# Convolution read from PSUM, a rotary attention with its queues reordered, and a strain attention whose rows VectorE collects

## The chip, the cores and the metric

One NeuronCore of one Trainium2 chip runs the whole program. The metric is the device time of one launch in microseconds; a kernel's time is the median of its runs. Five engines work side by side, each with an in-order queue: TensorE (PE, its weight loads PEld), VectorE (DVE), ScalarE (ACT), GpSimd (POOL) and SyncE (SP, which here issues transfers). They meet through semaphores. TensorE's clock has two levels, 1.2 and 2.4 GHz; the profile gives the granted share (1.00 is 2.4 GHz throughout, 0.50 is 1.2 GHz throughout).

## The reference

A stack of four layers on a residual stream of 4 batches x 1024 positions x 128 channels. Each layer normalizes the stream and adds two branches to it. Three of the branches matter here:

- **L0 attention, a gated delta rule.** q, k and v are projections of x, each followed by a causal depthwise convolution of four taps and silu. q and k are divided by their L2 norms per head (8 heads of 128), and a recurrence over positions with a decay and a step size per head follows. Its output is gated, normalized and projected.
- **L2 attention, a strain attention.** Each position looks at the 64 positions up to itself. Per head, the difference of two feature vectors is taken, a GELU is applied, and two dot products give a bond logit and a damage value; logit - 10 sigmoid(damage) goes through a softmax, which weighs the values of the window.
- **L3 attention, a rotary attention.** One head of 128 channels with an interleaved rotary embedding:

```
Q = rope_rotate(x @ Wq + bq);  K = rope_rotate(x @ Wk + bk);  V = x @ Wv + bv
A = causal(Q K^T / sqrt(C));  out = softmax(A) @ V @ Wo + bo
```

## The kernel before

Channels lie on the 128 partitions, positions on the free axis. Each branch is a function that opens a block and writes out, engine by engine, the order of that engine's work; nothing plans it, and the only links between engines are semaphore counts. The stages run one after another, so that what one stage saves the whole saves.

**`delta_rule` (L2344), front part, once per batch.** For each of 18 features (8 heads of q, 8 of k, 2 x 128 channels of v) PE projects two blocks of 512 positions into PSUM banks 0 and 1 (L2589). ACT copies each block into the SBUF tile `raw` behind three zero columns (L2688), and writes the first tap into `acc` (L2692). DVE adds the three other taps, each a scalar_tensor_tensor over 1024 positions with `raw` shifted and `acc` (L2849), and every tap waits for the one before it. ACT applies silu into `qkT` or `vT` (L2680). For q and k POOL squares the result in two halves (L2442), and PE adds up the squares of a head into one row of banks 6 and 7 with a one-hot weight (`norms`, L2581: one matmul of 128 rows per half, three features behind the projection). Behind the 18 features ACT copies both banks out (L2713), PE turns them (8 transposes, L2618), ACT takes a square root (L2715), and DVE refines it; then the recurrence over chunks of 128 begins. A batch starts when the one before has ended.

**`strain_attention` (L1939).** 4 batches x 4 groups of heads, and 64 window slots to a group. Slot o: DVE, or POOL for slots 2, 5 and 7 of every eight, subtracts (L2000) into one of eight buffers `soft`; ACT applies the GELU (L2185); PE reduces each pair of slots into `p_l` (L2123), which frees the buffers. Eight slots make a fold. ACT copies a fold's 128x512 result into `rows` (`collect_rows`, L2163), after the fourth GELU of the next fold; PE turns it back (`turn_back`, L2060, after the second pair of that next fold), and DVE spreads it into `raw` two folds behind (`collect`, L2216). Once a group DVE forms shifted logits (`shifts`, six pieces from slot 24 on), ACT exponentiates them (`exponential`, L2174, after slot 33 of the next group), SP writes the weights to memory in a skewed layout and reads them back as a band (L2029, L2033), PE turns the bands from slot 53 on (`weigh`, L2083) and DVE copies them (L2249).

**`rotary_attention` (L1761).** A loop over 4 batches on each engine. PE projects q and k, plain and swapped, for 512 positions into the four banks of `p_s` (L1820); DVE rotates them (L1891 to L1896); the same for the other half; then the values (L1827, L1901); then 8 row tiles j of 128 queries. For tile j: PE scores and mask (L1837, L1839), DVE maximum and its negative (L1909, L1912), ACT exponential with a sum (L1863), DVE reciprocal and scaling (L1916, L1918), PE transposes (L1802), DVE copies (`move`, L1882), PE weighs the values (L1810), ACT copies (L1869). Last come two output projections (L1848) and two additions to the stream (L1924). DVE's order in step j decides the overlap:

```
highest(j)  ->  weights(j-1): reciprocal, scale  ->  move(j-1), which waits for the transposes of j-1
```

Of the kernel before, what the change touches and what calls it, by code (L numbers as in the profile page):

```python
# [14 lines left out]
ACT = mybir.ActivationFunctionType  # L15
# [1745 lines left out]
def rotary_attention(core):  # L1761
# [4 lines left out]
    with st.ctx:  # L1766
# [11 lines left out]
         out_t_s, y_s, out_s) = (st.sem(n) for n in (  # L1778
             "x", "proj", "chain", "rotated", "turn", "moved", "score", "top", "ntop", "exp", "inv", "norm",
             "pv", "out_t", "y", "out"))  # L1780
        table_s = st.sem("table", ahead=False)
        block = st.block()
        groups = [(j, g) for j in range(QT) for g in range(1 if j < 4 else 2)]
        first_group = {j: 2 + groups.index((j, 0)) for j in range(QT)}
# [7 lines left out]
        def _(pe):  # L1792
            pe.wait_ge(core.arrived["L3"], 16)
            done = AHEAD

            def transposes(b, j):
                pe.wait_ge(norm_s, b * QT + (done + j + 1))
                for g in range(1 if j < 4 else 2):
                    n = first_group[j] + g
                    pe.wait_ge(moved_s, b * turns + (done + n - 1))  # L1800
# [5 lines left out]
            def weigh(b, j):  # L1806
                pe.wait_ge(moved_s, b * turns + (done + first_group[j] + (1 if j < 4 else 2)))
                pe.wait_ge(out_t_s, b * QT + (done + j))
# [5 lines left out]
            with pe.Fori(0, NB) as b:  # L1814
                pe.wait_ge(x_s, b + (done + 1))
                pe.wait_ge(exp_s, b * QT + done)
                for u in range(2):
                    pe.wait_ge(rotated_s, b * 4 + (done + 2 * u))
                    for n, name in enumerate(("L3_Wq", "L3_Wqs", "L3_Wk", "L3_Wks")):
                        last = nc.tensor.matmul(p_four[:, n, :], core.w(name), x[:, u * BLK:(u + 1) * BLK], start=True,  # L1820
                                                stop=True)
                    last.then_inc(proj_s, 1)
                for u in range(2):
                    pe.wait_ge(moved_s, b * turns + (done + u))
                    for t in range(4):
                        tile = u * 4 + t
                        last = nc.tensor.matmul(p_t[:, u, t * P:(t + 1) * P], x[:, tile * P:(tile + 1) * P],  # L1827
                                                core.w("L3_Wv"), start=True, stop=True)
                    last.then_inc(turn_s, 1)
                pe.wait_ge(rotated_s, b * 4 + (done + 4))  # L1830
                for j in range(QT + 2):
                    if j < QT:
                        wide = (j + 1) * P
                        pe.wait_ge(exp_s, b * QT + (done + j - 1))
# [6 lines left out]
                    if 1 <= j <= QT:  # L1841
                        transposes(b, j - 1)
                    if j >= 2:
                        weigh(b, j - 2)
# [1353 lines left out]
```

## Time and profile before

| | |
|---|---|
| time, median of 3 runs | 5579.66 us (5577.76 to 5587.32) |
| the profiled execution's own time | 5562.09 us |
| its span, first to last instruction | 5560.3 us |
| mean granted TensorE clock | 0.840 |
| busy share PE, DVE, ACT, POOL | 76%, 57%, 49%, 36% |
| front part of `delta_rule`, batch 0 | 48.1 to 175.4 us |
| strain attention, first to last GELU | 3370.0 to 4647 us |
| rotary attention | 5109.0 to 5384.0 us |

The profile is of one execution. Shares over the whole span average over stages with different limits; a stage is read by itself. "Idle before" in a row names what ended the wait ahead of it. Matmul ends are modelled. An instruction's duration can overlap that of the next on the same engine, so the pitch of a series is smaller than its mean.

### The profile page before, as it was taken

What the parts mean: (1) busy time and instruction counts of PE and PEld (TensorE: products, weight loads), DVE (VectorE), ACT (ScalarE), POOL (GpSimd) and SP (SyncE); (2) the same over time, 40 slices, a digit from 0 to 9 for tenths busy, and PEclk for the clock granted to TensorE, in tenths of its full rate; (3) what the DMA queues carried; (4) which work ended last, traced back from release to release, by engine and by line L of the source; (5) the groups of instructions that cost most, each with busy time, mean ns of one, the idle gap of its engine ahead of it and who ended that gap; (6) DMA issues with size and microseconds to landing.
All of it is one profiled execution on the core that took longest, in us unless ns stands there. A gap on an engine that the chain in (4) does not pass through costs nothing. (4 is left out here: it accounts for less than half of the span.)

```text
span 5560.3 us, 98629 instructions
## 1 busy us (share of the span) xinstructions
PE 4206.1 (76%) x39449; PEld 2768.5 (50%) x39449; DVE 3152.4 (57%) x4799; ACT 2733.3 (49%) x4218; POOL 1980.0 (36%) x1513
## 2 busy tenths in 40 slices
PE   7898799699779848888487586777777776177668
PEld 3786488289568823333374572223323334165443
DVE  6445644744654427776134116898899896162442
ACT  5322422522332215556244447999999994062112
POOL 3332432333233232210222525666666662450000
PEclk9887888888888769999687798889989996587878
DMA  3000000000000022221010120221222122121000
GB/s 130 2 2 2 1 2 2 0 2 2 1 1 2 2 89 65 77 75 50 30 59 33 57 91 31 46 46 23 46 46 36 33 46 46 43 66 39 0 0 15
DMA packets 154491, 186.60 MB, mean 34 GB/s; under 512 B 79904, under 2 KB 120488, under 8 KB 150600
## 3 DMA queue, kind: packets, MB, share of 16 engines
q1 hardware_dynamic: 142440, 158.13, 10.7%
q0 software_dynamic: 11616, 22.39, 1.2%
q8 instruction: 308, 5.05, 0.4%
q14 instruction: 127, 1.04, 0.1%
HBM read 99.25 MB, written 83.04 MB: 33 GB/s over the span
## 5 line engine op out<-in xcount | busy, mean ns | idle before, releaser
L2185 ACT ACTIVATE strain_soft<-strain_soft,strain_pos 128x1024 f32<-128x1024 f32 x1024 | 1087.9, 1149 | 32.4 <-DVE strain_soft L2000 31.7
L2000 POOL TENSOR_TENSOR strain_soft<-strain_feats 128x1024 f32<-128x1024 f32 x384 | 838.7, 2192 | 450.1 <-PE strain_p_l L2123 439.5
L2123 PE MATMUL strain_p_l<-strain_soft,par_L 128*32 128x512 f32 x4096 | 600.2, 668 | 353.0 <-ACT strain_soft L2185 200.4
L2000 DVE TENSOR_TENSOR strain_soft<-strain_feats,strain_p_f 128x1024 f32<-128x1024 f32 x640 | 760.7, 1213 | 143.3 <-PE strain_p_l L2123 140.9
L2744 ACT ACTIVATE delta_ysb<-delta_ps 128x256 f32<-128x256 f32 (+1 forms) x384 | 146.6, 383 | 707.7 <-PE delta_ps L2531 616.4
L1433 ACT ACTIVATE heads_probs<-heads_p 128x512 f32<-128x512 f32 (+3 forms) x768 | 335.4, 490 | 292.8 <-PE heads_p L1331 246.1
L2466 POOL TENSOR_TENSOR delta_vT<-delta_vT,par_L0a 128x256 f32<-128x256 f32 x384 | 279.1, 741 | 481.8 <-DVE delta_tt L2825 214.2
L1472 DVE TENSOR_REDUCE heads_tops<-heads_p 128x2 f32<-128x1024 f32 (+3 forms) x384 | 351.3, 953 | 115.7 <-PE heads_p L1354 80.0
L2123 PEld LDWEIGHTS strain_p_l<-strain_soft,par_L 128*32 128x32 f32 x4096 | 90.1, 114 | 618.5 <-DVE strain_raw L2216 304.7
L2849 DVE SCALAR_TENSOR_TENSOR delta_acc<-delta_raw,par_L0a,delta_acc 128x1024 f32<-128x1024 f32 x216 | 367.1, 1722 | 26.8 <-ACT delta_acc L2692 21.7
L2442 POOL TENSOR_TENSOR delta_square<-delta_qkT 128x512 f32<-128x512 f32 x128 | 193.4, 1532 | 310.1 <-ACT delta_qkT L2680 310.1
L2833 DVE TENSOR_TENSOR delta_tm<-delta_tm,delta_ps 128x256 f32<-128x256 f32 (+1 forms) x320 | 134.2, 420 | 244.9 <-PE delta_ps L2542 238.7
L2542 PE MATMUL delta_ps<-delta_ysb,delta_tt 64*64 64x64 f32 x4608 | 229.6, 235 | 10.4 <-ACT delta_ysb L2744 1.1
L2531 PE MATMUL delta_ps<-delta_tm,delta_vT 64*64 64x64 f32 x5120 | 214.0, 238 | 16.6 <-DVE delta_tm L2827 14.6
L2552 PE MATMUL delta_ps<-delta_tt,delta_ysb 64*64 64x64 f32 x5120 | 224.7, 228 | 0.0
L2581 PE MATMUL delta_ps<-delta_square,par_L0a 128*128 128x512 f32 x256 | 147.0, 662 | 88.7 <-POOL delta_square L2442 88.7
L2542 PEld LDWEIGHTS delta_ps<-delta_ysb,delta_tt 64*64 64x64 f32 x4608 | 196.0, 149 | 28.0 <-ACT delta_ysb L2744 28.0
L2531 PEld LDWEIGHTS delta_ps<-delta_tm,delta_vT 64*64 64x64 f32 x5120 | 193.7, 153 | 26.6 <-issue 26.6
L1396 PE MATMUL heads_p_o<-heads_probs,heads_value 128*32 128x384 f32 (+3 forms) x1920 | 195.7, 445 | 13.1 <-ACT heads_probs L1433 13.1
L2456 POOL TENSOR_TENSOR delta_dec<-delta_dec,par_L0a 128x512 f32<-128x512 f32 x64 | 80.1, 1270 | 345.8 <-ACT delta_dec L2727 345.6
L2552 PEld LDWEIGHTS delta_ps<-delta_tt,delta_ysb 64*64 64x64 f32 x5120 | 195.5, 144 | 0.0
L1354 PE MATMUL heads_p<-heads_ring 64*128 64x512 bf16 (+3 forms) x768 | 135.2, 349 | 36.7 <-DVE heads_tops L1472 17.9
(534 smaller groups left out, 8874.5 us busy)
## 6 DMA issues: line engine op xcount, KB each, us to landing
strain_band<-bands SPq DMA_DIRECT2D x16, 2048.0 KB, 7.8
heads_ring<-image SPq DMA_DIRECT2D x64, 256.0 KB, 3.9
bands<-strain_weight SPq DMA_DIRECT2D x32, 512.0 KB, 9.3
exp_got<-sent SPq DMA_DIRECT2D x97, 132.0 KB, 2.2
image<-heads_parts SPq DMA_DIRECT2D x48, 256.0 KB, 2.7
sent<-fill SPq DMA_DIRECT2D x26, 396.0 KB, 4.2
results<-heads_taken SPq DMA_DIRECT2D x32, 256.0 KB, 2.0
exp_home<-back SPq DMA_DIRECT2D x16, 512.0 KB, 3.7
```

The lines of the kernel that those rows point to most:

```text
L1396: last = nc.tensor.matmul(p_o[part, lead // 2 * P:], value[:, b % 2, t, head:head + 32], probs[:, g % 3, r, lead::2, :], start=(t == 0), s ...
L1433: nc.scalar.activation(probs[:, g % 3, r, a // P:z // P, :], p_2[:, (2 * j + r) % 3, 0:z - a].rearrange("p (t q) -> p t q", q=P), ACT.Exp, ...
L1472: nc.vector.tensor_reduce(tops[:, :, t, c:c + 1], room[:, :, 0:wide], AX_X, ALU.max).then_inc(free_s, 1)
L2000: neng.tensor_tensor(soft[:, o % FOLD, :], feats[:, group % 2, order(o) + 1:order(o) + 1 + T], of, ALU.subtract).then_inc(sem, 1)
L2123: last = nc.tensor.matmul(p_l[quarter, m % 2, :], core.w("L2a_out")[:, at:at + 32], soft[:, 2 * pair + par, half * BLK:(half + 1) * BLK], ...
L2185: nc.scalar.activation(soft[:, o % FOLD, :], soft[:, o % FOLD, :], ACT.Gelu, bias=pos[:, order(o):order(o) + 1]).then_inc(gelu_s, 1)
L2442: nc.gpsimd.tensor_tensor(square[:, m % 4, :], part, part, ALU.mult).then_inc(nt_s, 1)
L2466: nc.gpsimd.tensor_tensor(bl[g][:, l % 2, :, :], mp[g], core.w("joins")[:, l * HB:(l + 1) * HB].rearrange("p (o t) -> p o t", o=1).to_broa ...
L2531: last = nc.tensor.matmul(v0[g][rows, h, :], bl[g][rows, l % 2, h, :], core.w("ident_half")[rows, :] if l == 0 else tm[g][rows, h, :], sta ...
L2542: last = nc.tensor.matmul(v1[g][rows, h, :], tt[g][rows, h, :], ysb[g][rows, h, :], start=True, stop=True, tile_position=(i * HB, i * HB))
L2552: last = nc.tensor.matmul(v2[g][rows, h, :], ysb[g][rows, h, :], tt[g][rows, h, :], start=True, stop=True, tile_position=(i * HB, i * HB))
L2849: nc.vector.scalar_tensor_tensor(out=acc[:, i % 2, :], in0=raw[:, i % 2, j:j + T], scalar=taps[:, i, j:j + 1], in1=acc[:, i % 2, :], op0=A ...
```

## The change

Three stages change. In `delta_rule` the copies into `raw` go: PE projects feature i into banks 0-1 or 2-3 in turn, ACT takes the last tap straight from PSUM, and DVE's three taps read PSUM and write a shifted part of `acc`. The norms are gathered for two features at a time: four matmuls with 32 output rows each, at four column positions, into one bank, two features later than before; one copy and four transposes follow in place of two and eight, and the square root and one product are split in two halves. In `strain_attention` `collect_rows` moves from ACT to DVE, to the head of the fold after next, and the exponential moves from slot 33 to 35. In `rotary_attention` the loops are written out; PE projects the next batch's first half behind tile 7's transposes and the values ahead of the second half; DVE's step j is maximum(j), move(j-1), weights(j); and the next batch's input copy, the outputs and the first rotation overlap.

```diff
@@ rotary_attention, PE
+            project(0, 0)
+            for b in range(NB):
                 for u in range(2):
-                    pe.wait_ge(rotated_s, b * 4 + (done + 2 * u))
...
+                    values(b, u)
+                if b > 0:
+                    joined(b - 1, 1)
+                project(b, 1)
+                pe.wait_ge(rotated_s, b * 4 + 4)
+                for j in range(QT + 2):
+                    if j < QT:
+                        scores(b, j)
+                    if 1 <= j <= QT:
+                        transposes(b, j - 1)
+                    if j == QT and b + 1 < NB:
+                        project(b + 1, 0)
+                    if j >= 2:
+                        weigh(b, j - 2)
+                joined(b, 0)
+            joined(NB - 1, 1)
@@ rotary_attention, ACT
+                    if j == 1 and b + 1 < NB:
+                        inputs(b + 1)
@@ rotary_attention, DVE
+            for b in range(NB):
+                rotate(b, 0)
+                if b > 0:
+                    result(b - 1, 0)
+                for u in range(2):
+                    keep_values(b, u)
+                if b > 0:
+                    result(b - 1, 1)
+                rotate(b, 1)
+                for j in range(QT + 1):
+                    if j < QT:
+                        highest(b, j)
+                    if j >= 1:
+                        move(b, j - 1)
+                    if j < QT:
+                        weights(b, j)
@@ strain_attention
-VALUE_AT, DAMAGE_AT, SHIFT_AT, TURN_AT, EXP_AT, SUM_AT, WEIGH_AT, OUTPUT_AT = 11, 13, 24, 39, 33, 44, 53, 100
+VALUE_AT, DAMAGE_AT, SHIFT_AT, TURN_AT, EXP_AT, SUM_AT, WEIGH_AT, OUTPUT_AT = 11, 13, 24, 39, 35, 44, 53, 100
@@ strain_attention, ACT
-                    if o % FOLD == 3 and group + o > 3:
-                        collect_rows(group * FOLDS + o // FOLD - 1)
@@ strain_attention, DVE
+            def collect_rows(m):
+                reach(dve, back_s, m)
+                dve.wait_ge(red_s, (m + 1) * FOLD)
+                nc.vector.tensor_copy(rows[:, :], p_l[:, m % 2, :]).then_inc(rows_s, 1)
...
                 for o in range(WIN):
+                    if o % FOLD == 0 and group * FOLDS + o // FOLD >= 2:
+                        collect_rows(group * FOLDS + o // FOLD - 2)
@@ delta_rule, PE
+                def norms(k):
+
+                    pe.wait_ge(nt_s, b * (4 * DH) + (done + 4 * k + 4))
+                    for m in range(4):
+                        nc.tensor.matmul(ps[m * 32:(m + 1) * 32, 6, :], core.w("pick_head")[:, P - 1 - k:P - 1 - k + 32],
+                                         square[:, m, :], start=(k == 0), stop=(k == DH - 1),
+                                         tile_position=(0, m * 32)).then_inc(sq_s, 1)
+
+                for i in range(FEATS):
+                    if i >= 4 and i % 2 == 0:
+                        norms(i // 2 - 2)
+                    pe.wait_ge(conv_s, b * (FEATS * 3) + (done + 3 * max(i - 1, 0)))
                     for u in range(2):
-                        pe.wait_ge(rawc_s, b * (FEATS * 2) + (done + 2 * i + u - 1))
-                        nc.tensor.matmul(ps[:, u, :], core.w("L0a_qkv")[:, i * P:(i + 1) * P], core.norm_block(b, u),
+                        nc.tensor.matmul(ps[:, i % 2 * 2 + u, :], core.w("L0a_qkv")[:, i * P:(i + 1) * P], core.norm_block(b, u),
                                          start=True, stop=True).then_inc(proj_s, 1)
@@ delta_rule, ACT
-                        nc.scalar.activation(raw[:, i % 2, TAPS - 1 + u * BLK:TAPS - 1 + (u + 1) * BLK], ps[:, u, :],
-                                             ACT.Copy).then_inc(rawc_s, 1)
...
-                    nc.scalar.activation(acc[:, i % 2, :], raw[:, i % 2, 0:T], ACT.Copy, scale=taps[:, i, 0:1]).then_inc(tap0_s, 1)
+                    act.wait_ge(proj_s, b * (FEATS * 2) + (done + 2 * i + 2))
+                    nc.scalar.activation(acc[:, i % 2, :], projected(i), ACT.Copy, scale=taps[:, i, TAPS - 1:TAPS]).then_inc(tap0_s, 1)
...
-                    nc.scalar.activation(sq_rows[:, u * BLK:(u + 1) * BLK], ps[:, 6 + u, :], ACT.Copy).then_inc(sqc_s, 1)
-                act.wait_ge(sqt_s, b + (done + 1))
-                nc.scalar.activation(norm[:, :, :], nsq, ACT.Sqrt).then_inc(root_s, 1)
+                nc.scalar.activation(sq_rows, ps[:, 6, :], ACT.Copy).then_inc(sqc_s, 1)
+                act.wait_ge(sqt_s, b + (done + 1))
+                for u in range(2):
+                    nc.scalar.activation(half_of(norm, u), nsq[u], ACT.Sqrt).then_inc(root_s, 1)
@@ delta_rule, DVE
-                        nc.vector.scalar_tensor_tensor(out=acc[:, i % 2, :], in0=raw[:, i % 2, j:j + T], scalar=taps[:, i, j:j + 1],
-                                                       in1=acc[:, i % 2, :], op0=ALU.mult, op1=ALU.add).then_inc(conv_s, 1)
+                        nc.vector.scalar_tensor_tensor(out=acc[:, i % 2, j:], in0=projected(i)[:, 0:T - j],
+                                                       scalar=taps[:, i, TAPS - 1 - j:TAPS - j], in1=acc[:, i % 2, j:],
+                                                       op0=ALU.mult, op1=ALU.add).then_inc(conv_s, 1)
```

## Rows read from the trace of the kernel before

**Rows 1.** Page, head: span of the profiled execution

```profile
span 5560.3 us, 98629 instructions
```

**Rows 2.** Three stretches: us; busy PE, PEld, DVE, ACT, POOL; PEclk; DMA share; GB/s

```profile
535.00:630.00 95.00, 65.77 (x138) 25.39 (x139) 86.65 (x50) 57.23 (x68) 48.31 (x32) 0.91 0.00 0
...
3372.00:4650.00 1278.00, 915.95 (x6429) 375.61 (x6430) 1122.32 (x1192) 1242.57 (x1244) 832.48 (x381) 0.90 0.19 38
...
5246.00:5314.00 68.00, 44.04 (x186) 30.68 (x185) 30.03 (x60) 11.21 (x26) 0.00 (x0) 0.82 0.00 0
```

**Rows 3.** Timeline of one convolution feature: start, us, engine, line, operation [idle before]

```profile
100.64 1.88 PE L2589 MATMUL delta_ps<-normed,par_L0a 128*128 128x512 f32 x4
...
100.73 1.06 ACT L2680 ACTIVATE delta_qkT<-delta_acc 128x1024 f32<-128x1024 f32 x1 [1.61 <-DVE delta_acc L2849]
...
103.30 1.15 ACT L2692 ACTIVATE delta_acc<-delta_raw,par_L0a 128x1024 f32<-128x1024 f32 x1
...
106.06 1.06 ACT L2680 ACTIVATE delta_qkT<-delta_acc 128x1024 f32<-128x1024 f32 x1 [1.61 <-DVE delta_acc L2849]
```

**Rows 4.** VectorE's costliest group, 500 to 640 us (batch 1): busy, mean ns | idle before

```profile
L2849 DVE SCALAR_TENSOR_TENSOR delta_acc<-delta_raw,par_L0a,delta_acc 128x1024 f32<-128x1024 f32 x54 | 91.8, 1722 | 6.4 <-ACT delta_acc L2692 5.1
```

**Rows 5.** Durations in ns (min/median/max) of five lines, whole span

```profile
L2849 DVE SCALAR_TENSOR_TENSOR delta_acc<-delta_raw,par_L0a,delta_acc x216: 1271/1943/2156, 53.9 to 1568.1; 128x1024 f32<-128x1024 f32 x108
...
L1007 DVE SCALAR_TENSOR_TENSOR route_part<-normed,par_L,route_part x8: 750/752/752, 5385.1 to 5403.3; 128x512 f32<-128x512 f32 x8
...
L1891 DVE SCALAR_TENSOR_TENSOR wide_part<-wide_p_s,par_L,wide_cos x16: 749/751/752, 5115.9 to 5330.1; 128x512 f32<-128x512 f32 x16
...
L2000 DVE TENSOR_TENSOR strain_soft<-strain_feats,strain_p_f x640: 1160/1214/1247, 3367.4 to 4640.0; 128x1024 f32<-128x1024 f32 x160
L2000 POOL TENSOR_TENSOR strain_soft<-strain_feats x384: 1892/2001/3345, 3360.7 to 4639.6; 128x1024 f32<-128x1024 f32 x192
```

**Rows 6.** Timeline of TensorE in the strain attention: four matmuls with 32 output rows

```profile
4000.88 1.06 PE L2123 MATMUL strain_p_l<-strain_soft,par_L 128*32 128x512 f32 x8 [1.11 <-ACT strain_soft L2185]
```

**Rows 7.** Timeline of ScalarE over one fold of the strain attention

```profile
4002.70 0.59 ACT L2163 ACTIVATE strain_rows<-strain_p_l 128x512 f32<-128x512 f32 x1
4003.18 8.43 ACT L2185 ACTIVATE strain_soft<-strain_soft,strain_pos 128x1024 f32<-128x1024 f32 x8
```

**Rows 8.** Strain attention, 3372 to 4650: a VectorE group, and two rows of the waits

```profile
L2249 DVE COPY strain_band_t<-strain_p_t 128x512 f32<-128x512 f32 x115 | 78.6, 683 | 2.0 <-PE strain_p_t L2083 2.0
...
DVE strain_soft L2000 <- PE strain_p_l L2123: 140.9, 168, 3.4
...
ACT strain_soft L2185 <- DVE strain_soft L2000: 31.7, 25, 2.4
```

**Rows 9.** One exponential, the band's read issued behind it, and the page's landing time

```profile
3810.07 1.91 ACT L2174 ACTIVATE strain_weight<-strain_raw 128x2048 f32<-128x2048 f32 x1
...
3824.07 0.33 SPq L2033 DMA_DIRECT2D strain_band<-bands  x1
...
strain_band<-bands SPq DMA_DIRECT2D x16, 2048.0 KB, 7.8
```

**Rows 10.** Rotary attention: first maximum of batches 1 and 3 (timeline of VectorE)

```profile
5199.72 0.29 DVE L1909 TENSOR_REDUCE wide_top<-wide_p_s 128x1 f32<-128x128 f32 x1 [0.17 <-PE wide_p_s L1839]
...
5336.23 0.29 DVE L1909 TENSOR_REDUCE wide_top<-wide_p_s 128x1 f32<-128x128 f32 x1 [0.16 <-PE wide_p_s L1839]
```

**Rows 11.** Rotary attention: ns (min/median/max) of maximum, exponential and scaling, 8 tiles x 4

```profile
L1909 DVE TENSOR_REDUCE wide_top<-wide_p_s x32: 290/758/1225, 5134.4 to 5368.9; 128x1 f32<-128x128 f32 x4, 128x1 f32<-128x256 f32 x4, 128x1 f32<-128x384 f32 x4, 128x1 f32<-128x512 f32 x4
...
L1863 ACT ACTIVATE wide_probs<-wide_p_s,wide_ntop x32: 367/741/1116, 5135.0 to 5370.4; 128x128 f32<-128x128 f32 x4, 128x256 f32<-128x256 f32 x4, 128x384 f32<-128x384 f32 x4, 128x512 f32<-128x512 f32 x4
...
L1918 DVE TENSOR_SCALAR wide_probs<-wide_probs,wide_inv x32: 286/520/754, 5136.0 to 5373.3; 128x128 f32<-128x128 f32 x4, 128x256 f32<-128x256 f32 x4, 128x384 f32<-128x384 f32 x4, 128x512 f32<-128x512 f32 x4
```

**Rows 12.** Rotary attention: TensorE's transposes of tile 7 and its weighing (timeline)

```profile
5237.65 1.09 PE L1802 MATMUL wide_p_t<-par_const,wide_probs 128*128 128x128 f32 x8 [0.52 <-DVE wide_probs L1918]
...
5240.82 2.02 PE L1810 MATMUL wide_p_o<-wide_probs_t,wide_value 128*128 128x128 f32 x16 [0.52 <-ACT wide_out_t L1869]
```

More of the change, by code:

```diff
@@ L1777, in rotary_attention, with reach @@
         (x_s, proj_s, chain_s, rotated_s, turn_s, moved_s, score_s, top_s, ntop_s, exp_s, inv_s, norm_s, pv_s,
-         out_t_s, y_s, out_s) = (st.sem(n) for n in (
+         out_t_s, y_s, out_s, table_s) = (st.sem(n, ahead=False) for n in (
              "x", "proj", "chain", "rotated", "turn", "moved", "score", "top", "ntop", "exp", "inv", "norm",
-             "pv", "out_t", "y", "out"))
-        table_s = st.sem("table", ahead=False)
+             "pv", "out_t", "y", "out", "table"))
         block = st.block()
         groups = [(j, g) for j in range(QT) for g in range(1 if j < 4 else 2)]
-        first_group = {j: 2 + groups.index((j, 0)) for j in range(QT)}
+        first_group = [2 + groups.index((j, 0)) for j in range(QT)] + [turns]
+        def reach(eng, sem, count):
+            if count > 0:
+                eng.wait_ge(sem, count)
         @block.gpsimd
@@ L1812, in weigh, with joined @@
                 last.then_inc(pv_s, 1)
-            with pe.Fori(0, NB) as b:
-                pe.wait_ge(x_s, b + (done + 1))
-                pe.wait_ge(exp_s, b * QT + done)
-                for u in range(2):
-                    pe.wait_ge(rotated_s, b * 4 + (done + 2 * u))
[L1819 to L1830, printed above, removed]
+            def joined(b, u):
+                pe.wait_ge(out_t_s, (b + 1) * QT)
+                reach(pe, out_s, b * 2 + u)
+                nc.tensor.matmul(p_y[:, :], core.w("L3_Wo"), out_t[:, u * BLK:(u + 1) * BLK], start=True, stop=True).then_inc(y_s, 1)
@@ new lines, in weights, with result @@
+            def weights(b, j):
+                dve.wait_ge(exp_s, b * QT + j + 1)
+                nc.vector.reciprocal(inv[:, j:j + 1], total[:, j:j + 1]).then_inc(inv_s, 1)
+                dve.wait_ge(inv_s, b * QT + j + 1)
+                nc.vector.tensor_scalar(probs[:, j % 2, 0:(j + 1) * P], probs[:, j % 2, 0:(j + 1) * P], inv[:, j:j + 1], None,
+                                        ALU.mult).then_inc(norm_s, 1)
+            def result(b, u):
+                to = core.stream_block(b, u)
+                dve.wait_ge(y_s, b * 2 + u + 1)
+                nc.vector.scalar_tensor_tensor(out=to, in0=p_y[:, :], scalar=core.w("L3_bo"), in1=to, op0=ALU.add,
+                                               op1=ALU.add).then_inc(out_s, 1)
```

208 lines of the change are left out of this document (94 added, 114 removed).

## The prediction

> **What bounds the kernel now.** The span is 5560.3 us [rows 1], and the execution took 5562.09 us by the table of times. The median of the runs is 5579.66, that is 17.6 us more; the sum is made against 5562.09 and the 17.6 is added at the end. One part in 500 (11 us) is about the least difference from no change that can be measured here. I read busy time by stage first, because the whole-span shares average over stages with different limits, then the timeline inside each stage, then the waits.
>
> Three stages are touched [rows 2]. In the **convolution** VectorE is busy 86.65 of 95 us, ScalarE 57 and POOL 48: VectorE sets the pace. One feature goes from silu to silu in 106.06 - 100.73 = 5.33 us [rows 3], which is three taps of 1.72 us mean and little else [rows 4]. That mean is not the tap's own price: the quickest tap takes 1.271 us, the median 1.943 [rows 5], and POOL's squares run beside most of them (48.31 us in 95 [rows 2]). So two thirds of a microsecond of a slow tap is contention. In the **strain attention** ScalarE is busy 1242.57 of 1278 us and VectorE 1122.32 [rows 2]; ScalarE waited 31.7 us for VectorE, VectorE 140.9 us for buffers that TensorE frees [rows 8]. ScalarE is the bound, with VectorE close behind. In the **rotary attention** no engine is full (PE 44, DVE 30, ACT 11 of 68 us, clock 0.82 [rows 2]); a batch is a chain that changes engines. From the first maximum of batch 1 to that of batch 3 it takes 136.5 us, so 68.3 a batch [rows 10]. Batch 3's eight tiles run from 5336.23 [rows 10] to the last scaling's end, 5373.3 + 0.75 = 5374.05 [rows 11]: 37.8 us. The remaining 30.4 are the join: output projections, the new projections and both rotations.
>
> **The convolution, price of a tap.** The new tap reads PSUM and one SBUF operand in place of two from SBUF. No row shows a 1024-wide scalar_tensor_tensor from PSUM beside POOL; two rows bound it. At 512 columns the operation takes 0.751 us from PSUM and 0.752 from SBUF [rows 5], so alone it should be near 1.271; beside POOL it lies between that and 1.943. The nearest row is the strain attention's subtraction, one SBUF and one PSUM operand, 1024 columns, POOL two thirds busy: 1.160 to 1.247 us over 640 instructions, never slow [rows 5]. I take 1.27 and 0.04 for the semaphore between taps, 1.31; the ends stay for the range.
>
> The Trainium skill speaks against this edit: "VectorE: DVE Perf Modes", Rules for kernel authors, says to copy a matmul's result to SBUF first if many operations follow, and its section on the TRN2 errata gives 120 against 58 cycles of fixed cost, by my estimate 65 ns a tap or 14 us over 216 taps, 5409 us in place of 5395. The two rows at 512 columns show no such difference, so the rows decide.
>
> **Does VectorE stay the bound?** Per pair of features it needs 6 x 1.31 = 7.86 us. The loop that could be longer starts at the end of an odd feature's taps: silu 1.06 [rows 3], two squares at half of POOL's 2.0 us for 1024 columns [rows 5], norms 1.06 (four 32-row matmuls at once [rows 6]), two projections 1.88 and the first tap 1.15 [rows 3], some 0.3 of signals: 7.5 us. The projection of the next feature but one stands behind the norms in PE's queue, so this is a new wait, and it hides by 0.4 us. At 1.2 GHz norms and projections double and the loop is 10.4 us. PE's load falls from 65.77 in 95 us to about 2.4 in 3.9, with pauses of some 2 us; I allow one pair of nine at the low clock, 2.5 us a batch. Taps: 91.8 [rows 4] - 54 x 1.31 = 21.1 us less; with the allowance 18.6 a batch, **-74 us** in four. ScalarE (1.15 + 1.06 a feature) is covered by 3.9. In the fill the two copies of 0.59 (a 128x512 copy [rows 7]) go from the path once, and behind the loop one copy and four transposes less stand against two small extra operations: 1.5 us a batch, **-6**. Bounds: contention stays, 0; half clock throughout, 5.2 us a feature, about 0; all hidden, -84.
>
> **The strain attention.** A fold costs ScalarE 8.43 us of GELUs plus a copy that delays the next GELU by 0.48 [rows 7]. Removing 128 copies frees at most 61 us. VectorE's copy of that shape from PSUM takes 0.683 [rows 8]; in a series I count 0.59 because it overlaps its neighbour, 75 us for 127. Averaged over a group of 64 slots (1278/16 = 79.9 us [rows 2]): ScalarE's work falls from 79.9 - 2.0 of waits to 74.1; VectorE's rises from 1122.32/16 = 70.1, or 71.6 in the groups that carry all the work, to 76.3. So **the bound passes to VectorE**. It now idles 8.8 us a group for freed buffers; the new copy's own wait (the fold's last reduction) ends just before the wait that the next subtraction has anyway. Behind it in VectorE's queue stand the subtractions, and TensorE's turn_back waits for it, but the reduction it must not delay is two slots off. I take 77.1 us a group: -2.8 x 15.5 = **-43 us**. Ends: -61 and, if VectorE's burst of shifts stalls ScalarE more, 0.
>
> The exponential two slots later: the band lands 3824.07 + 7.8 - 3811.98 = 20 us after it [rows 9] and is needed at slot 53; 18 GELUs of 1.054, a table load of about 1.3 and a reduction give 21.4 us. Cost zero; the cover is 1.4 us, and beyond it the eight buffers. Without them 1 to 2 us a group, some 25 us. SP's queue holds nothing else then.
>
> **The rotary attention.** In the new step j the chain is maximum, negative, exponential, reciprocal, scaling; the move of tile j-1 fits beside the exponential. By medians times eight: 6.1 + 5.9 + 4.2 [rows 11] and about 0.75 a tile for the small operations and signals, 22.1 us. TensorE's work in a step (transposes of j-1, weighing of j-2, scores of j+1) is longer in tiles 4 to 6 even at 2.4 GHz: transposes 0.14 a tile, weighing 0.25 [rows 12], scores 0.24 (a quarter of 0.94 [rows 3]) and 0.3 for the mask, 4.2 against 3.5 us in tile 6. The larger of the two, summed: 23.4. For stretches at 1.2 GHz I add 4 (clock 0.82 today [rows 2]): 27 for 37.8. The join: transposes 1.1, projection 3.6 (eight instructions at 0.47 [rows 3]), two weighings 1.75 and 2.0, ScalarE's two last copies and an output projection 2, values 2.0 (eight tiles at a weighing's price), second output 1.1, projection 3.6, rotation 4.6 (six operations of 0.75 [rows 5] and gaps), scores 0.7: 23, with 1 for the clock 24 against 30.4. The first rotation, results and value copies now lie beside TensorE. Four loops and three joins: 4 x 10.8 + 3 x 6.4 = **-62 us**. Ends: full clock throughout, -80; 1.2 GHz throughout, loops of 38 and joins of 38, +23. Writing out the loop also drops its table load on ScalarE, which nothing waits for now; counted as nothing.
>
> **Sum.** -74 - 6 - 43 - 62 = -185: 5377 us in a profiled execution, 5395 as a median.
>
> **Rivals.**
> - *Contention stays* (one SBUF operand is enough to collide with POOL): taps keep 1.7 us, 5395 + 74 = 5469. For it: POOL is the cause of the slow taps. Against: 640 subtractions with one SBUF operand.
> - *The clock falls*: TensorE has less to do in both stages, convolution 0 and rotary 0: 5395 + 74 + 62 = 5531. For: 0.82 today where pauses are long. Against: 0.90 and 0.91 at 70% load with short pauses.
> - *VectorE as bound gives nothing back* in the strain attention: its six shift pieces already stall ScalarE: 5395 + 43 = 5438.
> - *The ring closes, and it is slower.* VectorE, now nearly full, stops at each fold's head until TensorE has ended the fold, and nothing fills the stop: 8.78 + 0.59 + 2.2 (two slots) = 11.6 us a fold for 9.99, +202 us: 5395 + 43 + 202 = 5640. It decides from 1.1 us a fold above today's 9.99, since the rest brings 142. For: VectorE waits up to 3.4 us for these reductions [rows 8]. Against: those waits are spare time today.
>
> **Numbers.** Forecast 0.69 (its own range 5350 to 5440), contention 0.08, clock 0.05, VectorE 0.12, ring 0.04, parts that cancel to within 0.2% 0.02. Faster by over 0.2%: 0.69 + 0.08 + 0.05 + 0.12 = 0.94. The range 5340 to 5470 leaves out the clock, the ring, no change and the edges of the forecast, about 0.19.
>
> **What would show it.** Taps of 1.25 to 1.32 us with no slow half, silu to silu near 4.0; ScalarE at 92 to 96% in the strain attention and VectorE over 95%, groups of 77 us; rotary batches of 51 us at a clock of 0.8 or more, with the maximum following the scaling at once. Wrong would be taps over 1.6, groups of 80, or rotary batches over 60.

## The result, and the profile after

The changed kernel takes 5348.69 us (median of 4 runs, 5343.72 to 5353.2), the kernel before 5578.71 in the same session: a ratio of 0.9587, 95% interval 0.957 to 0.9604. That is 230 us less, where 185 were forecast. In the two profiled executions it is 5562.09 - 5343.72 = 218.4 us, and this is what the traces have to account for:

| stage (how it is measured) | forecast | before | after | difference |
|---|---|---|---|---|
| convolution and what stands around it (start to the last product with the state) | -80 | 1896.1 | 1804.1 | -92 |
| strain attention (first to last GELU's start) | -43 | 1275.9 | 1234.0 | -42 |
| rotary attention (load of x to the last result) | -62 | 275.0 | 186.0 | -89 |

The three make -223; the stages that the change doesn't touch took 5 us more in this execution. So the forecast was too small by 27 in the rotary attention and, by this row, by 12 in the convolution; what that row is made of comes below.

**Convolution.** First VectorE's costliest group in batch 1 (500 to 640 us; busy, mean ns, idle before), which answers to [rows 4]:

```profile
L2888 DVE SCALAR_TENSOR_TENSOR delta_acc<-delta_ps,par_L0a,delta_acc 128x1023 f32<-128x1023 f32 (+2 forms) x54 | 67.9, 1280 | 5.8 <-ACT delta_acc L2731 4.5
```

Then durations in ns over the whole span (min/median/max), the taps' answering to [rows 5], with POOL's squares under them:

```profile
L2888 DVE SCALAR_TENSOR_TENSOR delta_acc<-delta_ps,par_L0a,delta_acc x216: 1271/1281/1284, 53.3 to 1478.8; 128x1023 f32<-128x1023 f32 x36, 128x1021 f32<-128x1021 f32 x36, 128x1022 f32<-128x1022 f32 x36
...
L2487 POOL TENSOR_TENSOR delta_square<-delta_qkT x128: 1034/1039/1041, 58.5 to 1474.7; 128x512 f32<-128x512 f32 x128
```

The slow half of the taps is gone: 54 taps cost 67.9 us for 91.8. POOL gained as well. In the kernel before, the same squares took half as long again:

```profile
L2442 POOL TENSOR_TENSOR delta_square<-delta_qkT x128: 1037/1570/2022, 59.1 to 1562.4; 128x512 f32<-128x512 f32 x128
```

So each had been making the other wait. Now the timeline of one pair of features (start, us, engine, line, operation, idle before), which answers to [rows 3]:

```profile
98.08 10.14 DVE L2888 SCALAR_TENSOR_TENSOR delta_acc<-delta_ps,par_L0a,delta_acc 128x1021 f32<-128x1021 f32 x8
...
99.40 1.06 ACT L2724 ACTIVATE delta_qkT<-delta_acc 128x1024 f32<-128x1024 f32 x1
...
100.60 2.04 POOL L2487 TENSOR_TENSOR delta_square<-delta_qkT 128x512 f32<-128x512 f32 x2 [1.79 <-ACT delta_qkT L2724]
...
102.69 1.06 PE L2626 MATMUL delta_ps<-delta_square,par_L0a 128*32 128x512 f32 x8 [1.29 <-POOL delta_square L2487]
103.23 1.06 ACT L2724 ACTIVATE delta_qkT<-delta_acc 128x1024 f32<-128x1024 f32 x1 [0.60 <-DVE delta_acc L2888]
...
103.68 1.98 PE L2635 MATMUL delta_ps<-normed,par_L0a 128*128 128x512 f32 x4
...
105.79 1.12 ACT L2731 ACTIVATE delta_acc<-delta_ps,par_L0a 128x1024 f32<-128x1024 f32 x1 [1.50 <-PE delta_ps L2635]
```

Silu to silu is 103.23 - 99.40 = 3.83 us, for 5.33. VectorE's row is one unbroken run of eight taps. The chain silu, squares, norms, projection, first tap can be followed down the rows from 99.40 to 105.79 + 1.12 = 106.91; the tap that needs it begins at 98.08 + 10.14 - 1.28 = 106.94. The loop that the forecast put at 7.5 us is hidden, by 0.03 us.

The row of -92 in the table is a sum with two signs. From the first tap's start to the last one's end the four batches took 93.2, 94.1, 94.1 and 94.1 us before and take 69.0, 70.3, 70.0 and 70.0 now, 96 us less. From there to the recurrence it is 5 us less. But the recurrence, the same instructions as before, took 1155.0 us for 1145.4. Here it is in batch 1, before and after (columns as in [rows 2]):

```profile
659.50:942.40 282.90, 270.41 (x4598) 253.15 (x4596) 125.64 (x316) 65.98 (x156) 94.17 (x115) 0.87 0.01 2
```

```profile
606.70:896.50 289.80, 279.41 (x4597) 261.07 (x4596) 126.01 (x316) 66.89 (x156) 94.46 (x115) 0.84 0.01 2
```

TensorE is busy 96% of it, and its granted clock was 0.84 for 0.87. In the four traces with the old taps and POOL's squares the recurrence took 1145 to 1152 us, in the nine with the new taps 1153 to 1159. Why the clock is lower there stays open.

**Strain attention.** The stage's window, which answers to the second of [rows 2]:

```profile
3278.00:4512.00 1234.00, 931.65 (x6402) 376.79 (x6402) 1166.61 (x1320) 1185.12 (x1117) 827.64 (x381) 0.88 0.20 39
```

Its waits (us in total, times, longest), which answer to [rows 8]:

```profile
PEld strain_p_l L2099 <- DVE strain_rows L2244: 75.0, 42, 3.4
...
DVE strain_soft L2039 <- PE strain_p_l L2162: 59.8, 56, 3.2
...
ACT strain_soft L2219 <- DVE strain_soft L2039: 47.5, 49, 1.9
```

ScalarE is at 96%, VectorE at 94.5%. VectorE waits 59.8 us for freed buffers where it was 140.9, ScalarE 47.5 for VectorE where it was 31.7: neither has ceased to wait for the other. The first of the waits has grown: TensorE's weight loads for `turn_back` waited 27.7 us for the rows when ScalarE copied them, and wait 75.0 us now that VectorE does.

**Rotary attention.** The first maxima of batches 1 and 3 and the last scaling of batch 1 (timeline of VectorE), which answer to [rows 10]:

```profile
5039.21 0.29 DVE L1920 TENSOR_REDUCE wide_top<-wide_p_s 128x1 f32<-128x128 f32 x1 [1.38 <-PE wide_p_s L1822]
...
5060.90 0.75 DVE L1938 TENSOR_SCALAR wide_probs<-wide_probs,wide_inv 128x1024 f32<-128x1024 f32 x1
...
5128.12 0.29 DVE L1920 TENSOR_REDUCE wide_top<-wide_p_s 128x1 f32<-128x128 f32 x1 [1.38 <-PE wide_p_s L1822]
```

The four loops as windows (columns as in [rows 2]):

```profile
4995.50:5017.30 21.80, 19.01 (x106) 14.04 (x105) 17.15 (x42) 8.60 (x23) 0.00 (x0) 0.93 0.00 1
5039.20:5061.70 22.50, 19.29 (x106) 14.21 (x105) 17.26 (x42) 8.61 (x23) 0.00 (x0) 0.92 0.00 1
5083.70:5106.10 22.40, 19.22 (x106) 14.14 (x105) 17.25 (x42) 8.61 (x23) 0.00 (x0) 0.92 0.00 1
5128.10:5150.50 22.40, 19.22 (x106) 14.14 (x105) 17.25 (x42) 7.66 (x22) 0.00 (x0) 0.92 0.01 1
```

A batch is (5128.12 - 5039.21) / 2 = 44.5 us, for 68.3. Its loop is 22.4 (to the end of the last scaling at 5061.65), the join 44.5 - 22.4 = 22.1. TensorE is busy 19.2 of 22.4 us, at a granted clock of 0.92; in the old loop it was 24.7 of 37.8 at 0.78.

### The profile page after: what moved, and what is told of

Same layout as the page of the kernel before. It is cut to its first block and busy times, and to the rows that moved or that the text cites. A ratio compares the mean times of both kernels' runs of the same rounds, so it can differ in the third digit from the quotient of the medians.

```text
span 5341.9 us, 98047 instructions
## 1 busy us (share of the span) xinstructions
PE 4113.5 (77%) x39433; PEld 2716.8 (51%) x39433; DVE 3100.9 (58%) x4931; ACT 2582.5 (48%) x3943; POOL 1915.1 (36%) x1512
## 5 line engine op out<-in xcount | busy, mean ns | idle before, releaser
L2219 ACT ACTIVATE strain_soft<-strain_soft,strain_pos 128x1024 f32<-128x1024 f32 x1024 | 1076.6, 1136 | 48.2 <-DVE strain_soft L2039 47.5
L2162 PE MATMUL strain_p_l<-strain_soft,par_L 128*32 128x512 f32 x4096 | 624.9, 700 | 269.9 <-DVE strain_raw L2252 156.9
L2039 DVE TENSOR_TENSOR strain_soft<-strain_feats,strain_p_f 128x1024 f32<-128x1024 f32 x640 | 756.3, 1214 | 60.5 <-PE strain_p_l L2162 59.8
L2888 DVE SCALAR_TENSOR_TENSOR delta_acc<-delta_ps,par_L0a,delta_acc 128x1023 f32<-128x1023 f32 (+2 forms) x216 | 271.2, 1280 | 23.5 <-ACT delta_acc L2731 18.4
L2487 POOL TENSOR_TENSOR delta_square<-delta_qkT 128x512 f32<-128x512 f32 x128 | 130.4, 1039 | 279.0 <-ACT delta_qkT L2724 279.0
L2587 PEld LDWEIGHTS delta_ps<-delta_ysb,delta_tt 64*64 64x64 f32 x4608 | 193.7, 147 | 27.7 <-ACT delta_ysb L2783 27.7
L2635 PE MATMUL delta_ps<-normed,par_L0a 128*128 128x512 f32 x288 | 149.6, 646 | 63.5 <-DVE delta_acc L2888 58.1
```

The lines of the kernel that those rows point to most:

```text
L2039: neng.tensor_tensor(soft[:, o % FOLD, :], feats[:, group % 2, order(o) + 1:order(o) + 1 + T], of, ALU.subtract).then_inc(sem, 1)
L2162: last = nc.tensor.matmul(p_l[quarter, m % 2, :], core.w("L2a_out")[:, at:at + 32], soft[:, 2 * pair + par, half * BLK:(half + 1) * BLK], ...
L2219: nc.scalar.activation(soft[:, o % FOLD, :], soft[:, o % FOLD, :], ACT.Gelu, bias=pos[:, order(o):order(o) + 1]).then_inc(gelu_s, 1)
L2587: last = nc.tensor.matmul(v1[g][rows, h, :], tt[g][rows, h, :], ysb[g][rows, h, :], start=True, stop=True, tile_position=(i * HB, i * HB))
L2635: nc.tensor.matmul(ps[:, i % 2 * 2 + u, :], core.w("L0a_qkv")[:, i * P:(i + 1) * P], core.norm_block(b, u), start=True, stop=True).then_in ...
L2888: nc.vector.scalar_tensor_tensor(out=acc[:, i % 2, j:], in0=projected(i)[:, 0:T - j], scalar=taps[:, i, TAPS - 1 - j:TAPS - j], in1=acc[:, ...
```

## The experiments

In each, expected times are in us as medians; the stage lengths are from the experiment's own trace.

**The three parts alone.** Each kernel is the one before with the diff's hunks of one function: `delta_rule`, `strain_attention` with its constants, or `rotary_attention`. Their cores:

```diff
-                        nc.vector.scalar_tensor_tensor(out=acc[:, i % 2, :], in0=raw[:, i % 2, j:j + T], scalar=taps[:, i, j:j + 1],
+                        nc.vector.scalar_tensor_tensor(out=acc[:, i % 2, j:], in0=projected(i)[:, 0:T - j],
```

> The kernel before with the convolution's part of the change alone. Theory (the parts are independent and the convolution's is worth what its stage lost in the changed kernel's trace, 92 us): 5579 - 92 = 5487 us, taps of 1.27 to 1.28 us with no slow half, one feature in 3.8. The forecast's own term would give 5579 - 80 = 5499. Rival (the parts help one another, for example by the clock that one stage hands to the next): under 5470 or over 5505, with the difference in a stage that this kernel does not touch.

```diff
+                    if o % FOLD == 0 and group * FOLDS + o // FOLD >= 2:
+                        collect_rows(group * FOLDS + o // FOLD - 2)
```

> The kernel before with the strain attention's part alone (rows copied by VectorE, exponential two slots later). Theory (independent, 42 us between the first and the last GELU): 5579 - 42 = 5537 us, ScalarE near 96% and VectorE near 94% busy in the stage, groups of 77.1 us. Rival (VectorE as the bound gives nothing back): 5570 or more.

```diff
+                    if j >= 1:
+                        move(b, j - 1)
+                    if j < QT:
+                        weights(b, j)
```

> The kernel before with the rotary attention's part alone. Theory (independent, 89 us by the stage's ends in the two traces): 5579 - 89 = 5490 us, batches of 44.5 us at a granted clock of 0.9 or more. The forecast's own term: 5579 - 62 = 5517, with batches of 51. Rival (the clock in the stage was high only because of the stages ahead of it): batches over 48 us in batch 0 and 1.

| part alone | median | ratio, interval | its stage in the trace |
|---|---|---|---|
| convolution | 5506.38 | 0.9866, 0.9847 to 0.9886 | last product with the state at 1810.6, -85.5 |
| strain attention | 5537.64 | 0.9931, 0.9907 to 0.9954 | 1233.9, -42.0 |
| rotary attention | 5486.48 | 0.9834, 0.9804 to 0.9865 | first to last maximum 151.4 for 234.5, -83.1; in the changed kernel 151.2 |

By the ratios these are 75, 38 and 93 us, 206 in all for the 230 of the whole change. The intervals reach 11 to 17 us to either side, so by the whole times the parts add up only as far as that. By the stages they add up better: 85.5 + 42.0 + 88.7 (the rotary attention from the load of x to the last result) = 216 for 223. The convolution alone stands 19 us above what was expected: 6 of it in its own stage, and in its profiled run the stretch from there to the strain attention, which nothing touches, took 1490 us for 1474. By its letter that is the rival's sign. But the run with all three parts and the exponential at slot 33 has the same 1490 us there, and the seven other runs with the new convolution have 1473 to 1484, so it is not a missing help of the other parts. Stages that are the same code vary by that much from run to run, and so from here on the stage's own length is read first.

**Squares by ScalarE, taps from SBUF as before.**

```diff
-                        nc.gpsimd.tensor_tensor(square[:, m % 4, :], part, part,
-                                                ALU.mult).then_inc(nt_s, 1)
+                                nc.scalar.activation(square[:, m % 4, :], qkT[:, i - 1, u * BLK:(u + 1) * BLK],
+                                                     ACT.Square).then_inc(nt_s, 1)
```

> The kernel before, taps still read from the SBUF copy, but the squares of the 16 features are made by ScalarE in place of POOL, so that POOL is idle during the taps. Theory (POOL's squares are what slows a tap that reads two SBUF operands): every tap near 1.27 us, no slow half; VectorE would need 3.9 us a feature and ScalarE 2 x 0.59 + 1.15 + 1.06 + 2 x 0.59 = 4.57, so ScalarE sets 4.7 us a feature for 5.33: 18 x 0.63 x 4 = 45 us less, 5534. Rival (the slow taps come from the SBUF operand itself, its shift by one to three elements or its buffer, and not from POOL): taps stay at 1.27 and 1.94 in turn, a feature takes 5.3 us or more, 5579 or above.

Measured 5513.22, ratio 0.9887 (0.9866 to 0.9908). The taps' durations:

```profile
L2848 DVE SCALAR_TENSOR_TENSOR delta_acc<-delta_raw,par_L0a,delta_acc x216: 1277/1285/1290, 53.9 to 1515.0; 128x1024 f32<-128x1024 f32 x108
```

The taps still read two SBUF operands, shifted as before, and none is slow. With POOL idle the median falls from 1.943 to 1.285 us, so POOL's squares were the cause of the slow half; the operand's shift and its buffer were not. A feature takes 4.40 us, which is ScalarE's 1.04 + 1.15 + 1.06 + 1.15 with nothing between them; the expected 4.7 had counted gaps, and each pair of half-size instructions without its overlap. The last product with the state comes 54 us earlier, where 45 were expected.

**The exponential back at slot 33, in the changed kernel.**

```diff
-VALUE_AT, DAMAGE_AT, SHIFT_AT, TURN_AT, EXP_AT, SUM_AT, WEIGH_AT, OUTPUT_AT = 11, 13, 24, 39, 35, 44, 53, 100
+VALUE_AT, DAMAGE_AT, SHIFT_AT, TURN_AT, EXP_AT, SUM_AT, WEIGH_AT, OUTPUT_AT = 11, 13, 24, 39, 33, 44, 53, 100
```

> The changed kernel with the exponential back at slot 33 (EXP_AT 33 in place of 35). Theory (the band is there in time either way, the forecast's zero): the strain attention takes 1234 us from first to last GELU as in the changed kernel, 5349 us, within 5 of it. Rival (the two slots spare ScalarE a stop behind VectorE's last shift piece, which the rows now push later): ScalarE waits 1 to 2 us a group before the exponential, 15 to 30 us more, 5364 to 5379.

The stage took 4525.6 - 3300.4 = 1225.2 us, 8.8 less than with slot 35; the median was 5351.98 (0.9592, 0.9576 to 0.9608), no different from the changed kernel's, since in this run the stage began 22.6 us later than in the changed kernel's, after the same code. Neither theory named this: the two slots are not free, and it is slot 33 that is the better one. (Five traces of the stage with slot 35 lie between 1233.9 and 1237.4 us.) The waits of the stage:

```profile
DVE strain_soft L2039 <- PE strain_p_l L2162: 51.6, 64, 2.6
...
ACT strain_soft L2219 <- DVE strain_soft L2039: 38.0, 49, 1.8
```

ScalarE's wait for VectorE falls from 47.5 to 38.0, which is about the 8.8 us.

**The exponential at slot 35, in the kernel before.** The same line, changed the other way.

> The kernel before with the exponential at slot 35 in place of 33 and nothing else. Theory (the exponential, 4.5 us of ScalarE with its two table loads, is a pause in which VectorE catches up, and two slots later it comes when the waits have been paid): 5 to 10 us more, 1281 to 1286 from first to last GELU for 1276, 5585 to 5590. Rival (in the kernel before VectorE is not full enough for it to matter): 1276, 5579.

Measured 5598.21, ratio 1.0031 (1.0019 to 1.0043); the stage 4672.3 - 3372.9 = 1299.4, 23.5 us more. This row answers to the last of [rows 8]:

```profile
ACT strain_soft L2185 <- DVE strain_soft L2000: 51.2, 44, 2.7
```

The wait grows by 19.5. So the move costs time by itself, more than either theory said, and it is the rows' copy that brought the whole 42 us and paid for it: 1275.9 - 1225.2 = 51 us with the exponential left at 33. Where ScalarE waits fits the theory's pause: with the exponential at 35 it waits before the GELU of slot 35 too (12.7 us in all here, 7.3 in the changed kernel), with the exponential at 33 hardly at all. Why the move costs 23 us in the one kernel and 9 in the other stays open.

**Rows of one fold in four back on ScalarE.**

```diff
-                    if o % FOLD == 0 and group * FOLDS + o // FOLD >= 2:
+                    if o % FOLD == 0 and group * FOLDS + o // FOLD >= 2 and (o // FOLD - 2) % 4 != 3:
...
+                    if o % FOLD == 3 and m >= 0 and m % 4 == 3:
+                        collect_rows(m)
```

> The changed kernel with the rows of one fold in four copied by ScalarE again, those of the other three by VectorE. Theory (VectorE, nearly full, now sets the groups; ScalarE has 3 us a group to spare): VectorE loses 2 x 0.68 and ScalarE gains 2 x 0.48 a group of 77.1, so groups of 76.0 to 76.5, 10 to 17 us less, 5332 to 5339. Rival (ScalarE sets the groups, its stops being short waits for VectorE that no share of the copies removes): 1 us a group more, 16 us, 5365.

Measured 5375.49 (0.9639, 0.9622 to 0.9655), the stage 1247.9, 14 us longer. VectorE had 9 us less to do, and only waited longer for buffers:

```profile
DVE strain_soft L2039 <- PE strain_p_l L2162: 81.0, 71, 2.8
...
ACT strain_soft L2224 <- DVE strain_soft L2039: 47.9, 47, 1.9
```

ScalarE's waits did not fall at all; its 14 us of extra work lengthened the stage by 14, near the rival's 16. The theory that VectorE alone sets the groups is wrong.

**ScalarE's feature copies put where it waits.**

```diff
-                    if o == 23 and group + 1 < ALL:
+                    if o == 31 and group + 1 < ALL:
                         features(group + 1)
```

> The changed kernel with the exponential at slot 33 (as e5_exp_33) and ScalarE's two copies of the next group's features after GELU 31 in place of GELU 23. Theory (ScalarE's own work sets the strain attention, and what it loses beside that are the 2 to 3 us a group that it waits for VectorE's subtractions behind the six shift pieces, at slots 27 to 33; work of ScalarE that is put there is free): 1.09 us of copies fall into the wait in 15 groups, 16 us less than the 1225 of the kernel with the exponential at 33: 1209 from first to last GELU, 25 less than in the changed kernel, 5324. Rival (VectorE, at 94%, sets the group, and ScalarE's waits only move): 1225 to 1234, 5340 to 5350.

Measured 5343.66 (0.957, 0.9557 to 0.9583), the stage 1232.0 us, 7 more than with the exponential at 33 alone, and ScalarE waited 42.1 us for VectorE. The opposite theory, that ScalarE's own work sets the stage and its waits are room, is wrong too: the copies were not free, and the waits grew by 4 us. This is the rival's range. The changed kernel, run beside it:

> The changed kernel once more, beside the run before this one and on the same chip. Every theory: 5349 us within 5, strain attention 1234.0 from first to last GELU, rotary batches of 44.5.

It took 5350.72 (0.9588, 0.9575 to 0.9601) and 1237.4 us in the stage; the changed kernel and three others with the same stage had 1233.9 to 1234.0.

**Ten buffers for eight.**

```diff
-        soft = st.sb("soft", [P, FOLD, T])
+        soft = st.sb("soft", [P, SOFTS, T])
...
-            reach(eng, red_s, group * WIN + o - FOLD + 1)
-            neng.tensor_tensor(soft[:, o % FOLD, :], feats[:, group % 2, order(o) + 1:order(o) + 1 + T], of,
+            reach(eng, red_s, group * WIN + o - SOFTS + 1)
+            neng.tensor_tensor(soft[:, (group * WIN + o) % SOFTS, :], feats[:, group % 2, order(o) + 1:order(o) + 1 + T], of,
```

> The changed kernel with the exponential at slot 33 and ten buffers instead of eight between the subtractions, the GELUs and the reductions of the strain attention (the transposed output shares the buffer of the output to make room). Theory (neither engine alone sets the stage: VectorE stops at the reductions when it is seven slots ahead, ScalarE stops at the subtractions once the shift pieces have used those seven slots up, and the eight buffers tie the two stops together): one to two slots of 1.05 us more lead a group, 15 to 30 us less than the 1225 of the kernel with the exponential at 33, 1195 to 1210 from first to last GELU, 5312 to 5327, and both engines' waits for each other fall. Rival (VectorE's or ScalarE's own work sets it): 1225 within 4, 5340 to 5350.

Measured 5335.56 (0.9571, 0.9551 to 0.9591), the fastest kernel of the study, though its interval overlaps that of the changed kernel. The stage is 4500.7 - 3289.7 = 1211.0 us, 14 less than with eight buffers, just short of the 15 that were the least expected; the median is 9 us above the range expected. The stage's window, then its waits:

```profile
3290.00:4501.00 1211.00, 906.41 (x6403) 372.53 (x6404) 1182.10 (x1320) 1181.30 (x1117) 819.75 (x381) 0.90 0.22 40
```

```profile
ACT strain_soft L2221 <- DVE strain_soft L2041: 28.4, 29, 2.3
...
DVE strain_rows L2246 <- PE strain_p_l L2164: 11.1, 12, 3.7
...
DVE strain_soft L2041 <- PE strain_p_l L2164: 4.6, 9, 1.0
```

VectorE's wait for buffers is all but gone (51.6 to 4.6) and ScalarE's is down to 28.4; both engines are now busy 97.6%. That is the mechanism the other runs circled: two nearly full engines in a ring. VectorE stops when it is seven slots ahead; then the shift pieces, from slot 24 on, hold it up, the seven slots are used up, and ScalarE stops: all but a few us of its waits lie at slots 25 to 35, in the kernel before and in every variant. Work taken from the one engine or put on the other moves those stops; room between them removes part of them.

VectorE lost 47 us of waits and the stage only 14, for VectorE's own work grew by 15 (1166.9 us with eight buffers and slot 33, 1182.1 here). As much is in one kind of shift piece, the subtraction of the maximum, which reads two SBUF operands. Its durations in ns in the kernel before, in the changed kernel and here:

```profile
L2234 DVE TENSOR_TENSOR strain_raw<-strain_raw,strain_top x32: 1216/2164/2518, 3481.4 to 4658.9; 128x1024 f32<-128x1024 f32 x32
```

```profile
L2270 DVE TENSOR_TENSOR strain_raw<-strain_raw,strain_top x32: 1205/1564/2471, 3386.1 to 4525.1; 128x1024 f32<-128x1024 f32 x32
```

```profile
L2272 DVE TENSOR_TENSOR strain_raw<-strain_raw,strain_top x32: 1206/2239/2998, 3391.4 to 4513.8; 128x1024 f32<-128x1024 f32 x32
```

The 32 cost 67.1, 49.1 and 65.1 us (49.2 with eight buffers and slot 33). Those with no subtraction of POOL beside them took 1.20 to 1.24 us in all three traces. It looks like the convolution's contention once more, though no run here takes POOL away to show it.

**VectorE's old order in the rotary loop, the new join kept.**

```diff
                     if j >= 1:
+                        weights(b, j - 1)
                         move(b, j - 1)
-                    if j < QT:
-                        weights(b, j)
```

> The changed kernel with VectorE's old order in the rotary loop alone: the maximum of tile j, then reciprocal and scaling of tile j-1, then its move. The new join stays. Theory (the loop's order carries most of the stage's gain): loops of 34.0 us in batch 0 and 37.8 in the others in place of 21.8 and 22.4, 58 us more, 5407; the joins stay at 22. Rival (most of the gain is the join's): loops under 30, at most 30 us more, 5379.

Measured 5417.74 (0.9722, 0.9703 to 0.9741), 69 us more than the changed kernel. The loops of batches 0 and 1:

```profile
5006.30:5043.60 37.30, 25.42 (x103) 18.16 (x102) 17.07 (x42) 8.99 (x22) 0.00 (x0) 0.73 0.00 1
5065.90:5105.50 39.60, 26.72 (x106) 19.08 (x105) 17.04 (x42) 9.26 (x23) 0.00 (x0) 0.72 0.00 0
```

The loop is even longer than the 37.8 us of the kernel before, at a lower clock (0.72 for 0.78). A batch is 61.6 us, of which the join is still 22. So the loop carries most of the gain, and the join keeps its own.

**The same, with four idle matmuls a tile in TensorE's pauses.**

```diff
                     if 1 <= j <= QT:
+                        for n in range(4):
+                            reach(pe, out_s, b * 2)
+                            nc.tensor.matmul(p_y[:, n * P:(n + 1) * P], core.w("ident"), q[:, 0:P], start=True, stop=True)
                         transposes(b, j - 1)
```

> The kernel of the run before this one, with four matmuls of 128 columns that nobody reads put into TensorE's queue ahead of each tile's transposes, where it waits for the scaling: TensorE has 0.9 us more to do a tile at 2.4 GHz, inside pauses of 1.2 to 2.4 us. Theory (about a third of what the old order cost was the clock that fell in its pauses): granted clock of the loops 0.95 or more, loops of 31 to 33 us, 5407 - 21 = 5386. Rival (the clock plays no part, or the fillers only delay the transposes): loops of 37 us or more, 5407 or above.

```profile
5015.00:5046.60 31.60, 26.17 (x168) 21.40 (x168) 17.04 (x42) 9.27 (x23) 0.00 (x0) 0.96 0.00 1
5068.70:5101.10 32.40, 26.55 (x168) 21.61 (x168) 17.01 (x42) 9.27 (x23) 0.00 (x0) 0.95 0.00 1
```

With more work in the queue the loops are 5.7 and 7.2 us shorter: the granted clock, of which 1 would be 2.4 GHz throughout and 0.5 1.2 GHz, rises from 0.72 to 0.95. VectorE's busy time is the same 17.0 in both. The median, 5407.53 (0.969, 0.9674 to 0.9706), is 10 us below the run before and not 21; between first and last maximum the trace shows 27 less (190.2 for 217.2). In these two traces the stretch behind the last maximum, the same code, took 203.6 us for 187.8, so part of the gain was lost there; whether the idle matmuls have to do with it stays open. So of the 17 us that the new order takes from a loop, about 7 are the clock and 10 the order itself.

## Why the prediction was right, and where it was not

The direction was right, and so were most of the steps. The measured 5348.69 lies 46 us under the forecast of 5395, 1.3 under the forecast's own range (5350 to 5440) and inside the wide one (5340 to 5470).

**Convolution, price of a tap.** Right: PSUM as the source ends the slow half. The pitch is 3.83 / 3 = 1.277 us, not 1.31, which is 1.8 us a batch. The rival that one SBUF operand is enough to collide with POOL fell with the 216 taps, all between 1.271 and 1.284, and the squares by ScalarE showed the cause that had only been argued. The Trainium skill, "GPSIMD Engine Reference", 1. Specifications, names contention with VectorE's instructions that have two SBUF inputs; the 1.943 and 1.285 agree. The Trainium skill's rule against the edit ("VectorE: DVE Perf Modes", Rules for kernel authors) does not show here, nor do the 65 ns a tap that the prediction estimated: a tap costs 1.281 from PSUM and 1.285 from SBUF with POOL idle.

**Convolution, the loop beside it.** That "it hides by 0.4 us" was too generous; it hides by 0.03. VectorE is the bound; what a quicker tap would still bring, no run shows. The wait is not "a new wait", nor do the norms come two features later than before: in both kernels the norms of feature i-3 stand ahead of the projection of feature i (`norms(i - 3)` before; now, at every second feature, those of i-4 and i-3 together). What is new is that two features leave it 7.7 us to hide in, for 10.7.

**Convolution, one pair of nine at the low clock.** Mis-sized. In batch 0 every feature after the first takes 3.82 to 3.86 us. In batch 1 the silus stand at 505.74, 509.91, 514.50, 518.59, 522.41, so the first three features lose 1.4 us together, waiting for TensorE's projections at a granted clock of 0.74 (501.8 to 515 us; 1.00 from there to 570), and the others nothing. Batches 2 and 3 lose 1.0 each. The allowance was 2.5 in each batch.

**Convolution, -80.** The taps were worth 96 us where -74 was forecast. Of these 22, about 7 are the tap's pitch and 6.5 the allowance. The other 8.5 are in the starting point: the forecast took the old taps' busy time, 91.8 us a batch, but first to last they took 93.9, and the pauses went too. What follows the taps gave 5, where 6 were forecast. The recurrence, which the forecast left as it was, took back nearly 10. So the stage's -92 comes closer to -80 than the steps do.

**Strain attention, -43.** The size held (-42, groups of 77.1, ScalarE 96%, VectorE 94.5% where over 95 was forecast), the reasons behind it only in part, and that the two agree so well is luck: the rows alone brought 51, and the exponential's move took 9 back. "Cost zero" for the exponential was wrong: 9 us here, 23.5 alone. The forecast asked whether the band arrives in time, which it does (the whole stage shows one wait for a band's landing, 0.8 us); it did not ask what the exponential is for VectorE: 4.5 us on ScalarE, two table loads included, in which VectorE catches up. "The bound passes to VectorE" was half right: VectorE and ScalarE set the stage together through eight buffers. VectorE's work came to 72.9 us a group, not 76.3, in part because the subtractions of the maximum ran 18 us quicker in all than before. The rival of the closed ring did not come: in 128 copies of the rows VectorE waited at one, for 1.2 us.

**Rotary attention, -62 against -89.** The steps were right (the maximum follows the scaling at once or within 0.4 us) and the allowance for the clock was wrong. The sum at the full clock was 23.4 a loop and 23 a join, and 22.4 and 22.1 came; the 4 and the 1 added for the clock "0.82 today" did not. The old clock was a product of the old order's pauses, as the filled run shows, and went with them. Loops gave 57 (four), joins 27 (three), and the first fill 4 that had been counted nowhere. The rival that the clock falls was on the wrong side: batches of 44.5 us, their loops at 0.92, where 51 at 0.8 or more was to show the step right.

## What to carry to other kernels

Before costing an instruction by its mean, look at its fastest and slowest: two kinds of one operation can point to another engine, and here moving the operand cured it as well as moving the other engine's work. When two engines both near full hand work round a ring of buffers, ask how many slots of lead a burst uses up; a slot more may be worth more than another split of the work, and a pause on one engine can be what the other lives on. Part of a gain can be lost in the next stretch, whose code is the same: read the stretches one by one before a sum is called explained. An allowance for a low clock belongs to the pauses that cause it: if the change removes the pauses, drop the allowance.

## What was not expected of the hardware

The contention slowed both sides: a 1024-wide tap from 1.28 to 1.94 us and POOL's square of 512 from 1.04 to 1.57 (medians). Matmuls that nobody reads made a loop shorter: with TensorE's records at 168 for 106 a loop, the granted clock went from 0.72 to 0.95 and the loop from 39.6 to 32.4 us.
